# A state-space image kernel: layer 0's scan adds the opposite direction's stored output itself, and both output stages are rearranged

**Profile.** The page is one execution under the profiler, slowest core; times in us unless marked ns, Lnnn a source line. Parts: engine busy times, 40 slices in busy tenths (PEclk is TensorE's granted clock), DMA queues, the critical chain, the costliest instruction groups (busy, mean ns, idle before and its releaser), DMA issues. The chain is left out here.

```text
span 29960.2 us, 220709 instructions
## 1 busy us (share of the span) xinstructions
PE 23943.2 (80%) x56446; PEld 9042.9 (30%) x56446; DVE 26267.2 (88%) x22439; ACT 16148.3 (54%) x26407; POOL 25221.1 (84%) x11112
## 2 busy tenths in 40 slices
PE   8777777777777777777777777776689988888887
PEld 3222222222222222222222222222234433333322
DVE  8899999999999999999999999998531189999984
ACT  2455555555555555555555555555222266666652
POOL 1699999999999999999999999998200089999972
PEclk9999999999999999999999999999889999999998
DMA  6433333333333333333333333333632267777765
GB/s 209 172 134 133 131 134 133 134 132 131 134 133 130 135 133 133 134 131 134 133 131 134 133 134 132 131 134 141 226 120 76 72 227 229 230 231 230 230 215 184
DMA packets 1243378, 4581.47 MB, mean 153 GB/s; under 512 B 254416, under 2 KB 292320, under 8 KB 876768
## 3 DMA queue, kind: packets, MB, share of 16 engines
q1 hardware_dynamic: 1136208, 4218.14, 40.2%
q10 hardware_dynamic: 105904, 349.22, 3.3%
HBM read 3908.27 MB, written 658.64 MB: 152 GB/s over the span
## 5 line engine op out<-in xcount | busy, mean ns | idle before, releaser
L868 DVE TENSOR_TENSOR_SCAN s_h<-s_dA,s_state,s_dbu 128x512 f32<-128x512 f32 x15296 | 18631.7, 1273 | 257.8 <-ACT s_dA L733 246.3
L806 POOL TENSOR_TENSOR s_dbu<-s_du,s_b_sb 128x1536 f32<-128x1536 f32 (+1 forms) x5634 | 17614.3, 3132 | 4.8 <-DVE s_h L868 2.9
L733 ACT ACTIVATE s_dA<-s_delta,s_negA 128x512 f32<-128x512 f32 x15360 | 10435.9, 687 | 8328.7 <-DVE s_h L868 8319.1
L607 PE MATMUL s_y_ps<-s_hc,s_ident 128*128 128x512 f32 x20992 | 10042.0, 597 | 1.5 <-DVE s_hc L878 1.5
L878 DVE TENSOR_TENSOR s_hc<-s_h,s_c_ps 128x1024 f32<-128x1024 f32 (+1 forms) x5632 | 6384.4, 1134 | 428.0 <-issue 406.6
L815 POOL TENSOR_TENSOR s_hc_pool<-s_h,s_c_sb 128x512 f32<-128x512 f32 x4864 | 6123.9, 1259 | 204.9 <-DVE s_h L868 200.6
L597 PE MATMUL s_c_ps<-s_bc,s_sel 96*128 96x512 bf16 x6400 | 2360.9, 388 | 3937.2 <-DVE s_hc L878 3936.3
L615 PE MATMUL s_y_ps<-s_hc_pool,s_ident 128*128 128x512 f32 x9728 | 5025.7, 598 | 0.0
L607 PEld LDWEIGHTS s_y_ps<-s_hc,s_ident 128*128 128x128 f32 x20992 | 4048.8, 193 | 2966.2 <-issue 2756.9
L823 POOL TENSOR_TENSOR s_du<-s_delta,s_u 128x1536 f32<-128x1536 f32 (+1 forms) x450 | 1125.1, 2500 | 2115.3 <-ACT s_delta L720 2071.1
L597 PEld LDWEIGHTS s_c_ps<-s_bc,s_sel 96*128 96x128 bf16 x6400 | 573.8, 97 | 7615.4 <-DVE s_hc L878 6576.6
(11 more groups left out here) (142 smaller groups left out, 14187.5 us busy)
## 6 DMA issues: line engine op xcount, KB each, us to landing
s_b_sb<-rows SPq DMA_DIRECT2D x1794, 1024.0 KB, 5.1
s_c_sb<-rows SPq DMA_DIRECT2D x1216, 1024.0 KB, 6.7
s_u<-U SPq DMA_DIRECT2D x257, 768.0 KB
Y<-s_yo ACTq DMA_DIRECT2D x256, 768.0 KB, 8.4
m_y<-Y SPq DMA_DIRECT2D x192, 1024.0 KB, 7.5
s_u<-U SPq DMA_DIRECT2D x193, 256.0 KB
U<-f_row SPq DMA_DIRECT2D x24, 2048.0 KB, 17.3
U<-f_col SPq DMA_DIRECT2D x24, 2048.0 KB, 7.1
```

The costliest lines, as they stand in the source:

```text
L607: last = pe.matmul(y_ps[:, t, :], ident[:, :], hc[:, s % 2, j, :], start=False, stop=nd > 1 and s == NS - 1)
L733: act.activation(dA[:, n % DECAYS, :], delta[g % 2][:, t, :], ACT.Exp, scale=negA[g % 2][:, a:a + 1]).then_inc(dA_ready, 1)
L806: pool.tensor_tensor(dbu[:, s % AHEAD, :, :], a, b, ALU.mult).then_inc(dbu_ready, 1)
L868: dve.tensor_tensor_scan(h[:, s % (2 * GROUP), j, :], dA[:, (n * J + j) % DECAYS, :], dbu[:, s % AHEAD, j, :], initial, ALU.mult, ALU.add) ...
```

**Old kernel.**

| | before |
|---|---|
| time, median of 3 runs (lowest to highest) | 29964.53 us (29957.32 to 29972.79) |
| profiled execution: its own time, its span | 29961.96 us, 29960.2 us |
| busy share of PE, DVE, ACT, POOL | 80%, 88%, 54%, 84% |
| DMA | 4581.47 MB, mean 153 GB/s |
| layer 0's output stage | from 20877 to 22079 us of the span |
| layer 1's output stage | from 29020 to 29960 us of the span |

**Computes.**

```
# layer 0
xs = stack([xr, xt, xr[..., ::-1], xt[..., ::-1]], axis=1)   # rows, columns, both reversed
... # delta, B, C from xs
def step(h, inp):
    h = exp(dl[..., None] * A) * h + (dl * ul)[..., None] * bl[:, :, None, :]
    return h, einsum('bkdn,bkn->bkd', h, cl)
ys = scan(step, ...) + Ds * u
y  = ys[:, 0] + ys[:, 2, :, ::-1]
yt = ys[:, 1] + ys[:, 3, :, ::-1]
y  = y + swap_rows_and_columns(yt)
x  = x + einsum('bdhw,md->bmhw', layer_norm(y) * ln_w + ln_b, out_proj_w)
# layer 1, for three variants of the image
ym = mamba(xn) ; branch = (ym * silu(z)) @ out_proj_w.T + skip_scale * xn
x  = x + (layer_norm(concatenate(branches)) * norm_w + norm_b) @ proj_w.T + proj_b
```

**Patch.** Layer 0's scan: in the units of the reversed directions (half of all), SyncE loads the stored output of the opposite direction for the same positions (prev), TensorE adds it, read backwards, into the sum with the identity as weights, and ScalarE writes the sum out backwards, to the place of that opposite direction in Y. Layer 0's output stage loads two directions per image in place of four: rows straight into the sum's buffer, columns in quarters through a ring of six. GpSimd's part is gone, ln_w is folded into the projection's weights and ln_b into a bias, and the scaling by rstd comes after the projection. Layer 1's output stage works on pairs of chunks (32 pairs), with rings of four for Y and Z; it folds the affine step in the same way.

```diff
+    BACK = K // 2 * NCH if nd > 1 else 0
+    def folds(g):
+        return bool(BACK) and g < units and g % (2 * BACK) >= BACK
+    def fold_of(g):
+        return g // (2 * BACK) * BACK + g % (2 * BACK) - BACK
+    def partner(g):
+        return g - BACK - g % NCH + NCH - 1 - g % NCH
...
+            def load_prev(g):
+                f, other = fold_of(g), partner(g)
+                wait(eng, prev_summed, f - 1)
+                eng.wait_ge(stored[other % 2], 16 * (other // 2 + 1))
+                eng.dma_start(prev[f % 2][:, :, :], Y[other]).then_inc(prev_in[f % 2], 16)
...
                     broadcast_c(g, 1)
+                    if folds(g + 1):
+                        load_prev(g + 1)
                     broadcast_b(g, 2)
...
                     last.then_inc(direct_done, 1)
+                if folds(g):
+                    f = fold_of(g)
+                    pe.wait_ge(prev_in[f % 2], 16 * (f // 2 + 1))
+                    for t in tiles:
+                        last = pe.matmul(y_ps[:, t, :], ident[:, :], prev[f % 2][:, t, ::-1], start=False, stop=False)
+                    if tiles[-1] == nd - 1:
+                        last.then_inc(prev_summed, 1)
...
-                act.activation(yo[q][:, 0:OWN, :], y_ps[:, 0:OWN, :], ACT.Copy).then_inc(evacuated, 1)
+                place = yo[q][:, 0:OWN, ::-1] if folds(g) else yo[q][:, 0:OWN, :]
+                act.activation(place, y_ps[:, 0:OWN, :], ACT.Copy).then_inc(evacuated, 1)
             def evacuate_pool(g):
                 act.wait_ge(summed_pool, (g + 1) * NSH)
-                act.activation(yo[g % 2][:, nd - 1, :], y_ps[:, nd - 1, :], ACT.Copy).then_inc(evacuated_pool, 1)
+                place = yo[g % 2][:, nd - 1, ::-1] if folds(g) else yo[g % 2][:, nd - 1, :]
+                act.activation(place, y_ps[:, nd - 1, :], ACT.Copy).then_inc(evacuated_pool, 1)
...
                 act.wait_ge(evacuated, g + 1)
                 if nd > 1:
                     act.wait_ge(evacuated_pool, g + 1)
-                act.dma_start(Y[g], yo[g % 2][:, :, :]).then_inc(stored[g % 2], 16)
+                if folds(g):
+                    f = fold_of(g)
+                    act.wait_ge(prev_in[f % 2], 16 * (f // 2 + 1))
+                act.dma_start(Y[partner(g) if folds(g) else g], yo[g % 2][:, :, :]).then_inc(stored[g % 2], 16)
...
+            def load_rows(b, t):
+                wait(sp, cen_ready, (b - 1) * NCHUNK)
+                sp.dma_start(ysum[:, b % 2, t, :].rearrange("p (c j) -> p c j", j=T), Yv[b, 0, t]).then_inc(rows_in[b % 2][t], 16)
+            def load_column(b, t, part):
+                n = piece(b, t, part)
+                wait(sp, cols_added, n - COL_RING + 1)
+                sp.dma_start(ycol[:, n % COL_RING, :].rearrange("p (c j) -> p c j", j=T),
+                             Yv[b, 1, t][:, part * CQ:(part + 1) * CQ, :]).then_inc(col_in[n % COL_RING], 16)
+            for b in range(B):
                 for t in range(ND0):
...
+                        last = pe.matmul(out_ps[:, c % 2, half, :], w_scaled[:, t, half * HALF:(half + 1) * HALF],
+                                         cen[:, c % 2, t, :], start=t == 0, stop=t == ND0 - 1)
                 last.then_inc(out_done, 1)
             def image(b, q):
+                pe.wait_ge(cols_added, (b + 1) * ND0 * QUARTERS)
+                for c in range(NCHUNK + 1):
                     if c < NCHUNK:
                         mean(b, q, c)
+                    if c:
                         variance(b, c - 1)
+                        project(b, c - 1)
+            for b in range(B):
+                image(b, b % 2)
...
             def scale(b, c):
                 m = b * NCHUNK + c
+                dve.wait_ge(out_done, m + 1)
                 dve.wait_ge(rstd_ready, m + 1)
+                dve.tensor_tensor(out_ps[:, c % 2, :, :], out_ps[:, c % 2, :, :],
+                                  rstd[0:HALF, :].unsqueeze(1).broadcast_to([HALF, 2, T]), ALU.mult).then_inc(scaled, 1)
...
-            STEPS = NCHUNK + 2
+                for half in range(2):
+                    last = dve.scalar_tensor_tensor(res[:, c % 2, half, :], out_ps[:, c % 2, half, :], bias[:, half:half + 1],
+                                                    xin[:, c % 2, half, :], ALU.add, ALU.add)
+                last.then_inc(res_ready, 1)
...
             def image(b, q):
                 for c in range(STEPS):
                     if c < NCHUNK:
                         centre(b, q, c)
+                    if not is_last(b):
+                        for step in range(c * ADDS // STEPS, (c + 1) * ADDS // STEPS):
+                            add_columns(b + 1, step // QUARTERS, step % QUARTERS)
                     if 1 <= c <= NCHUNK:
                         scale(b, c - 1)
+                        residual(b, c - 1)
+            for step in range(ADDS):
+                add_columns(0, step // QUARTERS, step % QUARTERS)
+            for b in range(B):
+                image(b, b % 2)
...
+            def load_yz(m):
+                b, c = divmod(m, NCHUNK)
+                slot = m % YZ_RING
+                wait(sp, gated_ready, m - YZ_RING + 1)
+                sp.dma_start(yb[:, slot, :, :], Yv[b, c]).then_inc(yz_in[slot], 16)
+                sp.dma_start(zb[:, slot, :, :], Zv[b, c]).then_inc(yz_in[slot], 16)
...
+            for p in range(PAIRS):
+                load_yz(2 * p)
+                load_yz(2 * p + 1)
+                if p:
+                    load_x(p - 1)
+            load_x(PAIRS - 1)
...
+            def out_proj(p):
+                pe.wait_ge(gated_ready, 2 * p + 2)
+                for side in range(2):
+                    g = (2 * p + side) % G_RING
+                    for r in range(2):
+                        pe.matmul(ps[r * CB:(r + 1) * CB, side, :], w_out[:, :], gated[:, g, r, :], start=True, stop=True)
+                for side in range(2):
+                    g = (2 * p + side) % G_RING
+                    last = pe.matmul(ps[side * CB:(side + 1) * CB, 2, :], w_out[:, :], gated[:, g, 2, :],
+                                     start=True, stop=True)
                 last.then_inc(op_done, 1)
...
+            def project(p, half):
+                pe.wait_ge(cen_ready, p + 1)
+                wait(pe, res_ready, 2 * p + half)
+                wide = slice(half * HALF, (half + 1) * HALF)
+                for side in range(2):
+                    pe.matmul(ps[0:HALF, OUT + side, :], w_first[:, wide], cen[:, p % 2, side, :], start=True, stop=False)
+                for side in range(2):
+                    rows = slice(side * CB, (side + 1) * CB)
+                    last = pe.matmul(ps[0:HALF, OUT + side, :], w_third[rows, wide], cen[rows, p % 2, 2, :],
+                                     start=False, stop=True)
...
+            for i in range(PAIRS + 2):
+                if i >= 2:
+                    project(i - 2, 0)
+                if 1 <= i <= PAIRS:
+                    mean(i - 1)
+                if i < PAIRS:
+                    out_proj(i)
+                if i >= 2:
+                    project(i - 2, 1)
+                if 1 <= i <= PAIRS:
+                    variance(i - 1)
...
+            def finish(p, half):
+                dve.wait_ge(out_done, 2 * p + half + 1)
+                dve.wait_ge(rstd_ready, p + 1)
+                dve.tensor_tensor(out_ps, out_ps, rstd[0:HALF, :, :], ALU.mult).then_inc(scaled, 1)
+                if half == 0:
+                    wait(dve, stored[p % 2], 16 * (p // 2))
+                dve.wait_ge(scaled, 2 * p + half + 1)
+                dve.scalar_tensor_tensor(res[:, p % 2, half, :, :], out_ps, bias[:, half:half + 1],
+                                         x1b[:, p % X_RING, half, :, :], ALU.add, ALU.add).then_inc(res_ready, 1)
+            for i in range(PAIRS + 2):
+                if i >= 2:
+                    finish(i - 2, 0)
+                if 1 <= i <= PAIRS:
+                    centre(i - 1)
+                if i < PAIRS:
+                    add_skip(i)
+                if i >= 2:
+                    finish(i - 2, 1)
```

More of the change, by code:

```diff
@@ L421, in scan_phase @@
         D_ident = [sb(f"D_ident{q}", [128, nd, 128]) for q in range(2)]
+        prev = [sb(f"prev{q}", [128, nd, T]) for q in range(2 if BACK else 0)]
         xd = sb("xd", [XROWS + rank, T])
@@ L458, in scan_phase @@
         D_ready, direct_done = sem("D_ready"), sem("direct_done")
+        prev_in, prev_summed = [sem(f"prev_in{q}") for q in range(2)], sem("prev_summed")
         OWN = nd - 1 if nd > 1 else nd
@@ L896, in layer0_output @@
     Yv = Y.rearrange("(b k c) p t j -> b k t p c j", b=B, k=K0)
+    QUARTERS = 4
+    CQ = NCHUNK // QUARTERS
+    LQ, WQ = L // QUARTERS, W // QUARTERS
+    COL_RING = 6
+    STEPS = NCHUNK + 2
     with ExitStack() as ctx:
@@ L907, in sem @@
             return nc.alloc_semaphore(f"m0_{n}")
-        yk = [sb(f"y{k}", [128, L // 2]) for k in range(K0)]
+        ycol = sb("ycol", [128, COL_RING, LQ])
```

(214 more changed lines are left out.)

174 lines of the change are left out of this document (43 added, 131 removed).

**Outcome.** The kernel now needs 2.7% less time.

| | before | after |
|---|---|---|
| time, median of 4 runs | 29966.99 us | 29156.65 us (29143.95 to 29161.63) |
| profiled execution: its time, its span | 29961.96, 29960.2 us | 29158.4, 29156.3 us |
| layer 0's scan | 19,833 us | 19,833 us |
| layer 0's output stage | 1,193 us | 778 us |
| layer 1's output stage | 946 us | 556 us |

The ratio is 0.9729, 95% interval 0.9712 to 0.9746: 810 us faster. A stage is counted from its first load of constants to that of the next stage, or to the end, so the old output stages come out up to 10 us off the 1,202 and 940 us that stand in the prediction. The other three stages moved by less than 2 us each.

A forecast was written before the change was run, and what follows sets the result against it. It took GpSimd to bound layer 0's scan, bytes and then TensorE layer 0's output, and the transfer rate layer 1's output. Sum: 29,964 + 20 - 400 - 180 = 29,400 us, 8 times in 10 between 29,250 and 29,600.

The forecast's parts named there:

- The scan: +20 us forecast: Layer 0's scan: additions in 128 units were to cost 20 us, at most 60.
- GpSimd sets the pace: Layer 0's scan: GpSimd never idles over ten units (781 us), while VectorE has 26 us of idle time.
- TensorE's additions vanish in slack: Layer 0's scan: three more products per reversed unit, about 0.9 us each, hold VectorE by 0 to 0.5 us, mostly absorbed.
- The rival: Layer 0's scan: backward-reading products take twice as long, +640 us, kernel at 30,030 us; chance of slower 0.03.
- Layer 0's output: -400 us forecast: Layer 0's output stage: from about 1,202 us to about 800 us, 400 less.
- 101 MB less at a rate of 223 GB/s: Layer 0's output stage: two directions loaded in place of four, 155 MB in place of 256, taking 700 us.
- 55 us of lead: Layer 0's output stage: the first image's 12.6 MB loaded ahead of the rest, 55 us.
- TensorE would be the next limit: Layer 0's output stage: as many matrix products as before, some 700 us of TensorE at a better clock.
- Layer 1's output: -180 us forecast: Layer 1's output stage: from 940 us to 760 us, 180 less.
- deeper rings and pairs: Layer 1's output stage: these, with fewer chained steps, let transfers run ahead, from 187 to 230 GB/s.
- At 230 GB/s that is 760 us: Layer 1's output stage: the same 175 MB moved at 230 GB/s takes 760 us, 180 less.
- TensorE at 665 us: Layer 1's output stage: TensorE busy for 665 us before the change, and the products stay.

**Why the direction was right and the size too small.**

The kernel became 810 us faster, where 565 was forecast (29,400 us, 29,250 to 29,600); 29,157 lies below the range. The output stages' changes, 414 us in layer 0 and 390 us in layer 1, make up the whole; 400 and 180 were forecast.

**The main cause, shown.** Both output stages of the kernel before were held by loads that SyncE issues in order, behind waits for buffers that came free late. In layer 1's output SyncE stood for 618 of 840 us at the load of XN, until the residual of four chunks earlier was done, and the next chunk's Y and Z could only be issued after it; GpSimd, the first engine of a chunk, waited for Z for 635 of the 840 us. Eight buffers for XN and x1 in place of four, in the kernel before and with nothing else changed, shortened this stage from 946 to 642 us, and the kernel by 1.0%. In layer 0's output SyncE stood for 755 of 1,110 us behind VectorE's column sums. Loading only two directions into double buffers, with GpSimd's sum left out and all else as before (the output then lacks the other two directions), shortened that stage from 1,193 to 863 us. So the freed loads account for about 300 of 390 us in layer 1, and together with GpSimd's sum, which was not left out alone, for 330 of 414 us in layer 0. The changed kernel frees layer 1's loads in its own way, not by eight buffers: with three buffers of two chunks, released earlier, and another order of issue, SyncE waits 131 of 480 us. What each of these gives there was not run.

**The scan: +20 us forecast, 0 measured.** It was said that GpSimd sets the pace and TensorE's additions vanish in slack. This held: 19,833 us in both kernels, GpSimd idle in neither. The rival, that products which read backwards take twice as long, did not come true: 1.02 us for a product read either way. The scan also took over the 101 MB that the output stage no longer loads (133 GB/s became 138): the whole kernel moves 4,581 MB before and after.

**Layer 0's output: -400 us forecast, -414 measured, close in part by luck.** The saving was put down to 101 MB less at a rate of 223 GB/s. This step failed: with the two directions left unloaded and nothing else changed the old stage became 46 us shorter; with as many bytes loaded again the new one became only 30 longer. What counted was the wait for buffers. Two buffers in place of one for each column direction of the old kernel gave 132 us with all four directions loaded. The sum was off too: 700 us and 55 us of lead were written as about 800, where they are 755; the lead, from the stage's first load to TensorE's first mean, measured 41 us. That TensorE would be the next limit, at a better clock, held: busy for 681 of 779 us at 0.94. The remaining 84 us lie in the rest (scaling after the projection, no affine step, another order), none of it run alone.

**Layer 1's output: -180 us forecast, -390 measured: the term that put the time out of the range.** That deeper rings and pairs would let the transfers run ahead was right; their rate was not. "At 230 GB/s that is 760 us" took about the highest rate seen in other stages (231 in layer 1's scan) for a ceiling. The profile of the stage before spoke against it: 187 GB/s at a DMA share of 0.60 is 312 at a share of 1, and 175 MB / 312 GB/s = 561 us; measured were 338 GB/s in mid-stage and 556 us for the whole. The page "DMA: Bandwidth & Descriptors" of the Trainium skill (Specifications) gives about 358 GB/s of HBM bandwidth per core, half of what it gives the stack that two cores share. The 338 of this trace lie near it, but slices of 12 us in the same stretch reach 377, so the trace does not show that figure to be the limit. The prediction also said that the products stay and put TensorE at 665 us, more than the whole stage then took. Those 665 us were at a granted clock of 0.86; with XN and x1 in eight buffers the same instructions took 582 at 0.98. The change also splits the third branch into 64-row products, two of which run together: 70.7 us for 256 instructions, 120.3 when made 128 rows deep. The Trainium skill has this in "TensorEngine Tiling (Array Packing)" (Overview, Theoretical Speedup), up to twofold for 64 rows; here it is 1.7. Made 128 rows deep throughout, they cost the stage only 22 us; that the DMA is the limit by then is argued. Of the deeper rings that the prediction counted on, those for Y and Z did little: four buffers in place of two gave the old stage nothing, because the wait was elsewhere, and two in place of four cost the new one 23 us in one trace, which the whole kernel's ratio does not show. Of the 86 us beyond what eight buffers for XN and x1 gave, some 22 go to the split products; what pairs, the earlier release of XN and the order of loads share of the rest was not run.

**What to carry to other kernels.**

Look at what the queue that issues the loads waits for before costing a stage by its bytes: a load that waits for a slow buffer holds every load behind it, and a deeper ring elsewhere gave nothing here. Estimate the ceiling of the DMA from rate over share in the stage itself (312 GB/s here, 338 measured), not from the fastest stage in sight. Busy time of TensorE at a clock below full shrinks once its waits go, so it is not a floor (665 us at 0.86 became 582 at 0.98).

**What the hardware showed that I had not expected.**

One core moved 338 GB/s over 480 us at a DMA share of 1.03, mostly through 768 KB loads, with 768 KB stores beside them. A product whose moving operand is read backwards took 1.02 us, as the forward one did. TensorE's granted clock (means between its two levels of 1.2 and 2.4 GHz; 1.00 is 2.4) was 0.86 where products waited on loads, 0.98 with the same products when the loads were freed, and 1.00 in mid-stage of the changed kernel.
